# Attention in a fused kernel: how the probabilities are turned before the product with the values

### What does this kernel compute?

```python
x = L0_attn_x                                   # (16, 256, 256)
xn = _layernorm(x, axis=-1)
# attention, 16 heads of 128, window 64
q, k, v = split(xn @ w_qkv.T);  q, k = _rope(q, k)
scores = einsum('bhnd,bhkd->bhnk', q, k) / sqrt(128)
valid = (j > i - 64) & (j <= i)
att = softmax(where(valid, scores, -inf), axis=-1)
s = einsum('bhnk,bhkd->bhnd', att, v) @ w_o.T
# gate: silu of a mixture of 16 experts (two per token) plus a shared one
g = _silu(_L0_ffn_ref(xn, ...))
x = x + s * g
```

### Which lines change?

TensorE no longer turns the probabilities (but for the last pair of units): VectorE turns the probabilities in blocks of 32 by 32. A transposed 128 x 128 tile needs its blocks moved between the four groups of 32 partitions too. The blocks on the diagonal stay in their group, and VectorE writes them straight into pT with four instructions; one more instruction turns nine blocks in place into `turned`, and for every pair of units SyncE issues eight DMAs that carry the other blocks to their partitions in pT. The value product follows four units behind the step, the output projection five. The normalisation moves from VectorE to ScalarE, and ScalarE's copy of the turned tile is gone but for the last pair. The scores get a second PSUM bank; k and qcos now have one buffer, pT three, turned two. Loads of the value and output weights, gathers, gate and result steps of VectorE, ScalarE and GpSimd shift by four units with the lag.

```diff
+LAG = 4
+V_LAG = 2
+UNITS = NG * U
+BLK = 32
+BLKS = 10
+CARRIED = 9
+SCORE_COLS = BLKS * BLK
+LAST_PAIR = UNITS // 2 - 1
...
+def block_moves():
+    moves = []
+    for back in range(1, 3):
+        for g in range(4):
+            source, target = (g - back, g) if g >= back else (g + 6 - back, g + 6)
+            if g < back:
+                target = g + 4
+            moves.append((g, (g - back) % 4, source, target, 2 if g >= back else 1))
+    return moves
+MOVES = block_moves()
+def attended_bank(g):
+    return 4 if g < UNITS - LAG else 5 - g % 2
...
-            m["qcos"] = [sb(d, f"qcos{i}", [P, GT]) for i in range(2)]
-            m["qk"] = [[sb(d, f"qk{i}{k}", [P, GT]) for k in range(2)] for i in range(2)]
-            m["p"] = [sb(d, f"p{i}", [P, 384]) for i in range(2)]
-            m["pT"] = [sb(d, f"pT{i}", [P, 384]) for i in range(2)]
-            m["ao"] = [sb(d, f"ao{i}", [P, 2, SEQ], F32R) for i in range(2)]
+            sb(d, "qcos", [P, GT])
+            ao0 = sb(d, "ao0", [P, 2, SEQ], F32R)
+            q0, q1, k = [sb(d, n, [P, GT]) for n in ("q0", "q1", "k")]
+            m["qk"] = [[q0, k], [q1, k]]
+            m["p"] = [sb(d, f"p{i}", [P, SCORE_COLS]) for i in range(2)]
+            turned0 = sb(d, "turned0", [P, CARRIED, 2, BLK])
             m["nmax"] = [sb(d, f"nmax{i}", [P, 2]) for i in range(2)]
             m["psum_"] = [sb(d, f"psum_{i}", [P, 2]) for i in range(2)]
             m["rsum"] = [sb(d, f"rsum{i}", [P, 2]) for i in range(2)]
             sb(d, "pos_cur", [P, 2, GJ], I32)
+            m["turned"] = [turned0, sb(d, "turned1", [P, CARRIED, 2, BLK])]
+            m["ao"] = [ao0, sb(d, "ao1", [P, 2, SEQ], F32R)]
...
+            def move_blocks(n):
+                sp.wait_ge(s["d_turned"], 2 * n + 2)
+                if n >= 3:
+                    sp.wait_ge(s["d_pv"], 2 * n - 4)
+                for g, to, source, target, runs in MOVES:
+                    sp.dma_start(m["pT"][n % 3][to * BLK:(to + 1) * BLK, target:target + 6 * runs - 5:6, :, :].rearrange("p a k n -> p a (k n)"),
+                                 m["turned"][n % 2][g * BLK:(g + 1) * BLK, source:source + 6 * runs - 5:6, :, :].rearrange("p a k n -> p a (k n)")
+                                 ).then_inc(pT_in[n % 2], 16)
...
+            for g in range(UNITS):
+                if g + 3 < UNITS:
+                    rope(g + 3, (g + 3) % 2)
+                    if g % 2 == 0:
+                        pool.wait_ge(s["d_s"], g + 2)
+                    rope_sum((g + 3) % 2, ((g + 3) // 2) % 2)
+                if g >= LAG:
+                    fetch(*divmod(g - LAG, U))
...
+            def normalise(g, par):
+                act.wait_ge(s["d_rc"], g + 1)
+                for k, cols in enumerate((slice(0, 128), slice(128, 320))):
+                    last = nc.scalar.activation(m["p"][par][:, cols], m["p"][par][:, cols], ACT.Copy, scale=m["rsum"][par][:, k:k + 1])
+                last.then_inc(s["d_pn"], 1)
+            def transposed_out(g):
+                n, b = g // 2, g % 2
+                act.wait_ge(s["d_t"], b + 1)
+                to, x = m["pT"][n % 3], bank[b]
+                nc.scalar.copy(to[:, 0:4, b, :], x[:, 0:128].rearrange("p (a n) -> p a n", n=BLK))
+                nc.scalar.copy(to[64:128, 4:6, b, :], x[64:128, 128:192].rearrange("p (a n) -> p a n", n=BLK))
+                nc.scalar.copy(to[:, 6:10, b, :], x[:, 256:384].rearrange("p (a n) -> p a n", n=BLK)).then_inc(s["d_te"], 1)
...
-            def group(it, more):
-                for u in range(U):
-                    g, h = it * U + u, u // 2
-                    act.wait_ge(s["d_t"], g + 1)
-                    nc.scalar.copy(m["pT"][u % 2][:, :], bank[3][:, 0:384]).then_inc(s["d_te"], 1)
-                    if more or u + 1 < U:
-                        exps(g + 1, (u + 1) % 2)
-                    act.wait_ge(s["d_pv"], g + 1)
-                    nc.scalar.copy(m["ao"][u % 2][:, 0, :], bank[4][:, 0:SEQ]).then_inc(s["d_ahi"], 1)
...
+            def attended(g):
+                act.wait_ge(s["d_pv"], g + 1)
+                nc.scalar.copy(m["ao"][g % 2][:, 0, :], bank[attended_bank(g)][:, 0:SEQ]).then_inc(s["d_ahi"], 1)
+            for g in range(UNITS):
+                it, u = divmod(g, U)
+                tile = GJ + (g - V_LAG) // 2 - 1
+                normalise(g, g % 2)
+                if g > V_LAG and g % 2 == 0 and tile < NG * H:
+                    v_out(tile)
+                if g + 1 < UNITS:
+                    exps(g + 1, (g + 1) % 2)
+                if g == LAG:
+                    wait_slot_rows(act)
+                if g >= LAG:
+                    attended(g - LAG)
+                if g + 4 < UNITS:
+                    swap_halves(g + 4, g % 2)
...
             def masked_max(g, par):
-                dve.wait_ge(s["d_init"], 1)
-                wait_apart(dve, s["d_s"], g + 1, s["dve_carrier"])
-                for k, (cols, to) in enumerate(((slice(0, 128), slice(0, 128)), (slice(128, 320), slice(192, 384)))):
-                    last = nc.vector.tensor_tensor_reduce(out=m["p"][par][:, to], in0=bank[2][:, cols], in1=mask[:, cols], scale=-SCALE,
+                dve.wait_ge(s["d_s"], g + 1)
+                wait(dve, s["d_turned"], min(g - 1, 2 * LAST_PAIR))
+                for k, cols in enumerate((slice(0, 128), slice(128, 320))):
+                    last = nc.vector.tensor_tensor_reduce(out=m["p"][par][:, cols], in0=bank[2 + par][:, cols], in1=mask[:, cols], scale=-SCALE,
                                                           scalar=3e38, op0=ALU.add, op1=ALU.min, accum_out=m["nmax"][par][:, k:k + 1])
                 last.then_inc(s["d_max"], 1)
-            def normalise(g, par):
+            def reciprocals(g, par):
                 dve.wait_ge(s["d_exp"], g + 1)
                 nc.vector.reciprocal(m["rsum"][par][:, :], m["psum_"][par][:, :]).then_inc(s["d_rc"], 1)
-                dve.wait_ge(s["d_rc"], g + 1)
-                for k, cols in enumerate((slice(0, 128), slice(192, 384))):
-                    last = ts(m["p"][par][:, cols], m["p"][par][:, cols], m["rsum"][par][:, k:k + 1], None, ALU.mult)
-                last.then_inc(s["d_pn"], 1)
+            def turn_blocks(g):
+                n, b = g // 2, g % 2
+                dve.wait_ge(s["d_pn"], g + 1)
+                if n == 1 and b == 0:
+                    wait_slot_rows(dve)
+                if n >= 2 and b == 0:
+                    dve.wait_ge(pT_in[n % 2], 16 * len(MOVES) * (n // 2))
+                if g == 0:
+                    dve.wait_ge(s["d_zero"], 2)
+                if n >= 3 and b == 0:
+                    dve.wait_ge(s["d_pv"], 2 * n - 4)
+                p = m["p"][b][:, :].rearrange("p (a n) -> p a n", n=BLK)
+                for i in range(4):
+                    rows = slice(i * BLK, (i + 1) * BLK)
+                    nc.vector.transpose(m["pT"][n % 3][rows, i:i + 7:6, b, :], p[rows, i:i + 7:6, :])
+                nc.vector.transpose(m["turned"][n % 2][:, :, b, :], p[:, 0:CARRIED, :]).then_inc(s["d_turned"], 1)
...
+            def attended_lo(g):
+                dve.wait_ge(s["d_ahi"], g + 1)
+                tt(m["ao"][g % 2][:, 1, :], bank[attended_bank(g)][:, 0:SEQ], m["ao"][g % 2][:, 0, :].bitcast(F32), ALU.subtract).then_inc(s["d_alo"], 1)
+            for g in range(UNITS):
+                it, u = divmod(g, U)
+                if g < LAG:
+                    times_cos(g + 3, (g + 3) % 2)
+                if g + 1 < UNITS:
+                    masked_max(g + 1, (g + 1) % 2)
+                if LAG <= g < UNITS - 3:
+                    times_cos(g + 3, (g + 3) % 2)
+                if g < 2 * LAST_PAIR:
+                    turn_blocks(g)
+                if g + 1 < UNITS:
+                    reciprocals(g + 1, (g + 1) % 2)
+                if g >= LAG:
+                    attended_lo(g - LAG)
...
             def scores(g, par, b):
-                pe.wait_ge(s["d_rope"], 2 * (g // 2) + 2 if isinstance(g, int) else g + 2 - b)
-                wait(pe, s["d_max"], g)
+                pe.wait_ge(s["d_rope"], 2 * (g // 2) + 2)
+                wait(pe, s["d_max"], g - 1)
                 q, k = m["qk"][par]
                 at = b * SEQ
-                mm(bank[2][:, 0:128], q[:, at:at + 128], k[:, at:at + 128], start=True, stop=True)
-                mm(bank[2][:, 128:320], q[:, at + 128:at + 256], k[:, at + 64:at + 256], start=True, stop=True).then_inc(s["d_s"], 1)
+                mm(bank[2 + b][:, 0:128], q[:, at:at + 128], k[:, at:at + 128], start=True, stop=True)
+                mm(bank[2 + b][:, 128:320], q[:, at + 128:at + 256], k[:, at + 64:at + 256], start=True, stop=True).then_inc(s["d_s"], 1)
...
-            def units(it, first, end, more):
-                for u in range(first, end):
-                    g, (h, b) = it * U + u, divmod(u, 2)
-                    if more or u + 1 < U:
-                        scores(g + 1, ((u + 1) // 2) % 2, (u + 1) % 2)
```

(231 more changed lines are left out.)

84 lines of the change are left out of this document (8 added, 76 removed).

### What does the profiler show before the change?

One profiled execution on the slowest core, in us unless ns is written; L12 is line 12 of the kernel. 1 busy time (PEld: TensorE's weight loads), 2 busy tenths in 40 slices (PEclk: granted clock), 3 DMA queues, 4 the chain that ended last, 5 costly groups with the idle time before them and its releaser, 6 DMA issues.

```text
span 1354.4 us, 26021 instructions
## 1 busy us (share of the span) xinstructions
PE 1317.9 (97%) x8207; PEld 1168.2 (86%) x8207; DVE 944.6 (70%) x2848; ACT 977.8 (72%) x2601; POOL 856.8 (63%) x719
## 2 busy tenths in 40 slices
PE   5998999999999999999999999999999999999997
PEld 2677999888989898989898989898989898989996
DVE  7784555576777677767776777677767776777676
ACT  4656767787777777777777777777777777777775
POOL 0356767458666866686668666866686668667763
PEclk9999999999999999999999999999999999999999
DMA  8666556611001100100011001000110010001001
GB/s 312 261 226 212 167 168 167 167 48 39 9 17 47 29 5 16 48 28 5 16 48 28 5 17 48 28 5 17 47 28 6 17 47 29 5 17 44 21 1 32
DMA packets 50684, 83.84 MB, mean 62 GB/s; under 512 B 5121, under 2 KB 40065, under 8 KB 49793
## 3 DMA queue, kind: packets, MB, share of 16 engines
q1 hardware_dynamic: 43648, 63.40, 13.7%
q0 software_dynamic: 6912, 18.88, 5.8%
HBM read 55.00 MB, written 27.26 MB: 61 GB/s over the span
## 4 chain that ended last, share of the span: by engine, by line
PE 92%; ACT 2%; DMA 2%; DVE 2%; POOL 1%; issue 0%; SPq 0%; POOLq 0%; DVEq 0%; ACTq 0%
PE bank L1097 55%; PE bank L1355 6%; PE bank L1334 6%; PE bank L1281 6%; PE bank L1247 5%; PE bank L1280 4%; PE bank L1356 4%; PE bank L1258 2%; PE bank L1235 1%; PE bank L1115 1%; DMA xg<-in_x 1%; DMA slot_rows<-yc 0%; DMA xs<-xn_rows,slot_cur 0%; PE bank L1108 0%; PE bank L1203 0%
## 5 line engine op out<-in xcount | busy, mean ns | idle before, releaser
L487 POOL TENSOR_TENSOR rot<-rot,keep 128x512 f32<-128x512 f32 x256 | 333.0, 1301 | 316.2 <-ACT rot L676 315.4
L492 POOL TENSOR_TENSOR qk<-qcos,rot 128x512 f32<-128x512 f32 x256 | 328.2, 1282 | 41.5 <-DVE qcos L995 5.3
L1097 PE MATMUL bank<-xb,wqkv_hi 128*128 128x512 f32 x1024 | 343.1, 416 | 0.0
L1012 DVE TENSOR_SCALAR p<-p,rsum 128x128 f32<-128x128 f32 (+1 forms) x512 | 277.2, 581 | 9.0
L1003 DVE CUSTOM_DVE_ANT_0 p<-bank,keep 128x128 f32<-128x128 f32 (+1 forms) x512 | 145.9, 322 | 160.2 <-PE bank L1281 159.4
L1097 PE MATMUL bank<-wo_hi,ao 128*128 128x256 f32 x1024 | 244.9, 302 | 0.9 <-DVE ao L1053 0.9
L675 ACT COPY rot<-bank 64x512 f32<-64x512 f32 x256 | 149.1, 582 | 98.3 <-PE bank L1097 96.7
L685 ACT ACTIVATE p<-p,nmax 128x128 f32<-128x128 f32 (+1 forms) x512 | 216.3, 427 | 1.1 <-DVE nmax L1003 0.6
L1097 PE MATMUL bank<-xb,wqkv_lo 128*128 128x512 f32 x512 | 201.2, 393 | 0.0
L716 ACT CAST ao<-bank 128x256 fp32r<-128x256 f32 x256 | 95.4, 373 | 125.3 <-PE bank L1356 120.7
L995 DVE TENSOR_TENSOR qcos<-bank,keep 128x512 f32<-128x512 f32 x256 | 175.7, 686 | 7.0 <-ACT rot L676 6.7
(11 more groups left out here) (163 smaller groups left out, 2546.4 us busy)
## 6 DMA issues: line engine op xcount, KB each, us to landing
slot_rows<-yc SPq DMA_DIRECT2D x80, 128.0 KB, 2.4
we<-in_we SPq DMA_DIRECT2D x6, 1024.0 KB, 6.3
qkv_raw<-in_wqkv SPq DMA_DIRECT2D x9, 512.0 KB, 5.9
xg<-in_x SPq DMA_DIRECT2D x8, 512.0 KB, 9.2
xn_rows<-xn SPq DMA_DIRECT2D x8, 512.0 KB, 4.9
xT_groups<-xT_raw SPq DMA_DIRECT2D x8, 512.0 KB, 3.9
shared_rows<-ysh SPq DMA_DIRECT2D x8, 512.0 KB, 4.6
xb_raw<-xT_groups SPq DMA_DIRECT2D x8, 512.0 KB, 6.1
```

Source lines behind the costliest of these rows:

```text
L487: nc.gpsimd.tensor_tensor(rot, rot, sin, ALU.mult).then_inc(s["d_sin"], 1)
L492: nc.gpsimd.tensor_tensor(m["qk"][head_par][par][:, :], m["qcos"][par][:, :], m["rot"][par][:, :], ALU.add).then_inc(s["d_rope"], 1)
L1012: last = ts(m["p"][par][:, cols], m["p"][par][:, cols], m["rsum"][par][:, k:k + 1], None, ALU.mult)
L1097: last = mm(dst, w[a], v[b], start=start and i == 0, stop=stop and i == 2, skip_group_check=shared_bank)
```

### What were the times without the change?

| | before |
|---|---|
| device time, median of 3 | 1358.16 us |
| the profiled execution: its time, its span | 1356.33 us, 1354.4 us |
| TensorE matmuls busy | 1317.9 us (97%) |
| ScalarE busy | 977.8 us (72%) |
| VectorE busy | 944.6 us (70%) |
| GpSimd busy | 856.8 us (63%) |
| chain that ended last, share of TensorE | 92% |
| DMA queue of SyncE: packets, share of 16 engines | 43,648, 13.7% |
| slot_rows store, 128 KB: issue to landing | 2.4 us |

### What was expected?

The prediction took TensorE to bound attention: 1358 us, less 63 for the turning matmuls, plus 8 for late releases and 6 for the drain, gave 1309 us, 8 times in 10 between 1290 and 1345 us.

### Did it help?

New time over old: 0.9429, so faster.

The kernel after takes 1280.16 us, the median of 4 runs (1277.92 to 1281.1), against 1358.02 us before in the same comparison (4 runs, 1356.33 to 1358.44). The ratio is 0.9429, with a 95% interval of 0.9417 to 0.9441: 78 us faster. The profiled execution took 1280.7 us, its span is 1278.6 us, 75.8 us shorter than before.

The account below looks back on a forecast made before the run.

Parts of the forecast that it names:

- The path: Attention: TensorE sets the pace before and after; its turning matmuls are all on the path, other engines fit within 3.99 us.
- 0.25 us for the turning: TensorE's step in attention: the three turning matmuls hold it 0.25 us a unit, 63 us over 254 units.
- The charge of 8 us for late releases: Attention units: ScalarE, at about 3.54 us, has little slack; 0.03 us a unit added, 8 us.
- The estimates off the path: Per attention unit: VectorE near 2.8 us with five transposes at 0.9 us together, ScalarE about 3.54, GpSimd near 2.9.
- The DMAs: Between turn and value product: eight DMAs land within over 10 us; rival: issues over 1 us each, near 1420 us (slower: 0.12).
- The drain: Behind the last unit: the lag of four adds value products and output projections, 6 us, little given back at the start.

### Why the prediction missed on the size

**The main cause of the outcome.** The prediction was 1309 us, and the kernel takes 1280.16 us. Attention is bound by TensorE, and the three turning matmuls held it for 0.33 us in each of 256 units. Moving them, in all units but the last two, to VectorE and DMAs took the pace from 4.220 to 3.894 us a unit and the kernel from 1358.02 to 1280.16 us. With three transposes put back on TensorE in the changed kernel, and nothing else undone, the time went back to 1357.28 us and the pace to 4.222 us. With the turning done twice in the kernel before, the pace rose by 0.333 us, and the time to 1435.94 us. The pace is the distance from a unit to the next, in the median.

**The path, right.** The prediction said that TensorE bounds attention, that its turning matmuls are all on the path, and that the other engines fit under the new pace. All three hold: in 905 us of the middle of the kernel after TensorE is busy for 904.1, while ScalarE, the fullest of the others, needs 3.35 us of the 3.90 us of a unit.

**The term that was mis-sized: 0.25 us for the turning.** It was taken as the difference between the start of the turning records (804.48) and the start of the next record (804.73). That next record starts ahead of its work: it lasts 0.36 us where the same form lasts 0.28 us. The second record behind starts at 804.93, 0.20 us later, where such records otherwise follow one another after 0.12 us; so the first starts 0.08 us early, and the turning held TensorE for 0.33 us. This term made 63 us of what was 254 x 0.326 = 83 us by the pace: 20 of the 29 us between 1309 and 1280 us. The Trainium skill, "TensorE: Matmul & The Clock Gate", Part 4: PE-mode transpose, gives about 275 ns for a 128 x 128 bf16 transpose within a kernel. The float32 records here last about as long, 273 ns in the mean, but that is latency: issued back to back they hold TensorE 0.11 us each.

The turning records of the kernel before, 700 to 1200 us: busy us, mean ns of one, idle before.

```profile
L1334 PE MATMUL bank<-keep,p 128*128 128x128 f32 x354 | 57.9, 273 | 0.0
```

**The charge of 8 us for late releases, wrong.** The prediction held that ScalarE had little slack and charged 0.03 us a unit. In 905 us of the kernel after TensorE was idle for 0.9 us, and one more ScalarE copy per unit, which took ScalarE to 92% busy, cost 4.5 us in all (up to 5.4 us, as the kernel before ran 1.0 us apart in the two comparisons) and nothing in the median pace. The sign was wrong as well. The kernel before had late releases of its own: 19 times between 334 and 1317 us the weight load of the value product stood idle, 6.7 us in all, and 21 units took over 4.35 us; in sum the units lay 3.5 us above the median. By the starts of the score matmuls, 19 steps of TensorE between units 16 and 248 took 4.40 us and not 4.22, and each of the 19 idle weight loads lies in one of them: 19 x 0.18 = 3.4 us. The timeline of one of them, in the kernel before, shows how (ScalarE's copy of v, its tanh for the gate, its copy of the turned tile, and then the weight load):

```profile
796.07 0.59 ACT L680 COPY v<-bank 128x512 f32<-128x512 f32 x1
...
796.56 0.63 ACT L729 ACTIVATE g<-gate 128x512 f32<-128x512 f32 x1
...
797.09 0.47 ACT L712 COPY pT<-bank 128x384 f32<-128x384 f32 x1
...
797.67 0.30 PEld L1355 LDWEIGHTS bank<-pT,v 128*128 128x128 f32 x2 [0.35 <-issue]
```

The two extra pieces stand ahead of the copy, it ends at 797.56, and the load follows at 797.67. The view names no releaser ("issue"); that it was the copy is read from these times. In the kernel after, where the value product follows four units behind and needs no such copy, three units lie more than 0.13 us above the median, against those 21, and the sum above it is 1.1 us. With the three transposes put back on TensorE in the changed kernel, at the pace of the kernel before, it is one unit and 0.5 us. So it is not the quicker pace that took the slow units away but something in the rest of the change; whether the lag or the missing copy did it was not tested apart. Against the charge of 8 us stand 2.4 us gained, which is 10 us more of the 29.

The idle weight loads of the kernel before, 334 to 1317 us: who waited for what, us in total, times, longest; then TensorE's only wait in the kernel after, 328 to 1233 us.

```profile
PEld bank L1355 <- issue: 6.7, 19, 0.4
```

```profile
PE bank L1401 <- POOL k L566: 0.8, 1, 0.8
```

**The estimates off the path, partly wrong, and harmless.** VectorE's five transposes were put at 0.9 us and took 1.42 us, so VectorE came to 3.15 us a unit and not 2.8. ScalarE came to 3.35 us and not 3.54; about half of that difference is that the two scalings cover 0.75 us and not 0.86, the rest was not looked into. GpSimd came to 2.87 us as said. The Trainium skill, "VectorE: DVE Perf Modes", The three transpose paths, says that VectorE turns only 32 x 32 blocks and never a whole 128 x 128 tile. No run here tried a whole tile; the kernel turns blocks, and carrying them is what the eight DMAs pay for.

**The DMAs, right.** The prediction held that the eight DMAs of a pair would be in time, and feared an issue of over 1 us each. All instructions of that line in the kernel after: duration min, median, max in ns, then first and last start in us.

```profile
L457 SPq DMA_DIRECT2D pT<-turned x1016: 553/597/1642, 277.0 to 1262.6; - x170
```

Eight issues keep SyncE for 8 x 0.6 = 4.8 of the 7.8 us of a pair. TensorE waited for these blocks once, 1.7 us, and that was at the very end. How long they take to land the trace does not show; that this was the only wait shows them in time.

**The drain, too small.** The prediction added 6 us and little given back at the start. From unit 248 to the end the kernel after takes 8.0 us more although each of the 8 units should have been 0.33 us quicker, so the drain costs 10.6 us; the start gave back 0.6 us. Together that is 4 us more than was added, against the other two misses. With the transposes put back on TensorE, so at the pace of before, the same stretch is 8.6 us longer than in the kernel before. From the masked maximum of the last unit to the end it is 10.7 us before (1343.7 to 1354.4) and 19.6 us after (1259.0 to 1278.6). TensorE there, in the kernel after:

```profile
1255.29 0.49 PE L1401 MATMUL bank<-k,q 128*128 128x128 f32 x2 [2.19 <-POOL k L566]
...
1258.53 0.39 PE L1218 MATMUL bank<-wo_hi,ao 128*128 128x256 f32 x1 [0.62 <-DVE ao L1182]
...
1261.30 0.39 PE L1218 MATMUL bank<-wo_hi,ao 128*128 128x256 f32 x1 [1.25 <-DVE ao L1182]
...
1264.56 0.98 PE L1457 MATMUL bank<-pT,v 128*128 128x192 f32 x2 [1.73 <-DMA pT<-turned]
```

The scores of the last head wait for the rotary embedding, the output projections for the low half of the attended rows, and one value product for the DMAs of the last pair that they carry; there is no projection left to fill the gaps.

**The sum, by the profiled executions.** 1354.4 us, less 256 x 0.326 = 83.5 for the pace, less 3.5 for the slow units of before, plus 1.1 for those of after, less 0.6 at the start, plus 10.6 for the drain, gives 1278.5; the span is 1278.6 us. The terms are read from these same two traces, so this is an account of where the time went and no test. Against the prediction the three misses are 20 + 10 - 4 = 26 of the 29 us; the profiled executions lie 2 us nearer together than the medians, and the rest is rounding.

### What carries over to other kernels?

When an engine is full, what an instruction costs it is read from the pace: the distance between records of one kind on either side, or between two marks some units apart, never the start of the single record behind it, and not the duration of a record that overlaps its neighbours. Do not charge for "little slack" by feel: look whether the full engine shows idle time already. A longer distance between producer and consumer adds a drain (10.6 us here); late releases went away with this change too (2.4 us), though not shown to be by the distance. What lies off the path may cost more in total than what it replaces (per unit 1.42 us of VectorE, 0.84 us of ScalarE and 2.4 us of SyncE issue, for 0.33 us of TensorE) and still be a gain of 78 us.

### What did the runs show of the hardware?

- A float32 transpose of 128 x 128 on TensorE, one of three or six in a row, held it 0.11 us at a granted clock of 1.00 (2.4 GHz): three took 0.326 us by the pace when taken out, 0.333 us when added.
- VectorE's transpose of float32 took 0.479 us for 128 x 288 and 0.234 us for 32 x 64. From 64 to 288 columns it adds 0.245 us for 224, 1.1 ns a column, so of the small one about 0.16 us is a fixed part. This is an estimate from the two durations; it takes it that 32 and 128 partitions cost the same, which no run shows.
- Issuing one small DMA held SyncE 0.6 us in the median, with little between 8 KB (0.59 us) and 16 KB (0.61 us).
- In the drain TensorE's clock fell from 1.00 to 0.50, its lower level of 1.2 GHz, for the second of these two stretches; in the first, just before, TensorE had been busy for 5.8 of 11.2 us. Length; busy TensorE matmul, weight load, VectorE, ScalarE, GpSimd with their instructions; granted clock, DMA share, GB/s:

```profile
1253.00:1264.20 11.20, 5.77 (x39) 5.00 (x38) 7.04 (x28) 7.33 (x26) 2.10 (x2) 1.00 0.09 18
1264.30:1267.50 3.20, 2.94 (x13) 2.97 (x14) 0.42 (x1) 0.37 (x1) 0.00 (x0) 0.50 0.55 164
```

From the start of the turning records to the third output matmul it is 1.07 us in that stretch (1265.76 to 1266.83) and 0.57 us in the next step, back at 1.00 (1268.20 to 1268.77). So this dip is about 1.5 us of the drain, an estimate from these two figures and not measured apart.
